# Local-attention masks built from 32x32 triangles and 32-row products, with three moves in the order of work

## The diff under test

The two 128x128 staircase matrices and the staircase of maxima are replaced. The mask inside a diagonal 32x32 square is added by products of 32 rows and 32 columns (an identity strip times the two triangles); the rest of the mask and the maxima by products of 32 rows, whose moving data holds the maxima in the first row of each strip of 32 and zeros or MASKED below. Maxima are kept in the order (row of the group, group), so that one DMA places them in four partitions. Of the four groups' weighted features of a block, the second group's now stand between the turn of the context and the output product of the block before. In the first step the values' product stands ahead of the query scores, the first logarithms are loaded from ScalarE's queue, the last store of logarithms is issued ahead of the last queries' stores, and the copy of norms to `g_base` is made earlier.

```diff
@@ -837,10 +837,10 @@
                 mask_q = sb("mask_q", [P, P], BF16, scope)
                 triangles = sb("triangles", [P, 2, STRIP], BF16, scope)
                 ident_strips = sb("ident_strips", [P, PER_G, STRIP], BF16, scope)
-                stair_own_l = sb("stair_own_l", [P, P], BF16, scope)
-                stair_prev_l = sb("stair_prev_l", [P, P], BF16, scope)
-
-                stair_r = sb("stair_r", [P, HEADS, 2, P], BF16, scope)
+
+
+                coarse_keys = sb("coarse_keys", [P, P], BF16, scope)
+                coarse_steps = sb("coarse_steps", [P, GROUPS, 2, P], BF16, scope)
 
                 gmask = sb("gmask", [P, 2, P], BF16, scope)
 
@@ -906,7 +906,7 @@
                     split_stored = [S(f"split_stored{i}") for i in range(2)]
                     log_product, log_kept, log_max = S("log_product"), S("log_kept"), S("log_max")
                     log_stored = [S(f"log_stored{i}") for i in range(2)]
-                    norm_product, chain, spread = S("norm_product"), S("chain"), S("spread")
+                    norm_product, norm_kept, chain, spread = S("norm_product"), S("norm_kept"), S("chain"), S("spread")
                     stage = {}
 
                     def k32(n):
@@ -954,23 +954,29 @@
                         for n in range(STAGES):
                             jobs = ((k_high_ready, 0, k_dram, (0,)), (k_low_ready, 1, k_dram, (1,)),
                                     (q_high_ready, 2, q_dram[0], (0, 1)), (q_low_ready, 3, q_dram[1], (0, 1)))
+                            def store_logs():
+                                sp.wait_ge(log_kept, (n + 1) * GROUPS)
+                                sp.dma_start(log_k[n, :, :, :], logs_of(n)).then_inc(log_stored[n % 2], 16)
+
                             for ready, part, dst, dups in jobs:
+                                if n == STAGES - 1 and part == 3:
+                                    store_logs()
                                 sp.wait_ge(ready, n + 1)
                                 for dup in dups:
                                     for q in range(2):
                                         sp.dma_start(dst[n, :, dup, :, q, :, :].rearrange("r d i t -> d r (i t)"),
                                                      split[q * P // 2:(q + 1) * P // 2, n % 2, part, :, :]
                                                      .rearrange("p i t -> p (i t)")).then_inc(split_stored[n % 2], 16)
-                            sp.wait_ge(log_kept, (n + 1) * GROUPS)
-                            sp.dma_start(log_k[n, :, :, :], logs_of(n)).then_inc(log_stored[n % 2], 16)
+                            if n < STAGES - 1:
+                                store_logs()
                         for par in range(2):
                             sp.wait_ge(split_stored[par], 16 * 12 * (STAGES // 2))
                             sp.wait_ge(log_stored[par], 16 * (STAGES // 2))
 
                     def on_gpsimd(pool):
                         zero = [(ident16[:, :], 0.0), (mask_q[:, :], 0.0), (triangles[:, :, :], 0.0), (ident_strips[:, :, :], 0.0),
-                                (stair_own_l[:, :], 1.0), (stair_prev_l[:, :], 1.0),
-                                (stair_r[:, :, :, :], 0.0), (gmask[:, 0, :], LOCAL_SHARE),
+                                (coarse_keys[:, :], 1.0),
+                                (coarse_steps[:, :, :, :], MASKED), (gmask[:, 0, :], LOCAL_SHARE),
                                 (gmask[:, 1, :], 1.0), (strip_head[:, :], 0.0),
                                 (row_max[:, :], 0.0), (unscale[:, :], 1.0 / WSCALE)]
                         for view, value in zero:
@@ -996,11 +1002,12 @@
                             select(ident_strips[strip_rows, :, :], ALU.not_equal, 1.0, 0, [[0, PER_G], [-1, STRIP]], 1)
                             select(triangles[strip_rows, 0, :], ALU.is_ge, MASKED, 0, [[1, STRIP]], -1)
                             select(triangles[strip_rows, 1, :], ALU.is_ge, MASKED, 0, [[-1, STRIP]], 1)
-
-                        select(stair_own_l[:, :], ALU.is_ge, 0.0, 0, [[1, P]], -1)
-                        select(stair_prev_l[:, :], ALU.is_ge, 0.0, P - 1, [[-1, P]], -1)
-                        select(stair_r[:, :, 0, :], ALU.not_equal, MASKED, -1, [[0, HEADS], [-1, P]], 1)
-                        select(stair_r[:, :, 1, :], ALU.not_equal, MASKED, -P, [[0, HEADS], [1, P]], 1)
+                            select(coarse_keys[strip_rows, :], ALU.is_ge, 0.0, -4 * STRIP - 1, [[-1, P]], STRIP)
+                            select(coarse_keys[strip_rows, :], ALU.is_ge, 1.0, -1, [[-1, P]], STRIP)
+                            for side, first_row in ((0, 1), (1, 4)):
+                                steps = coarse_steps[strip_rows, :, side, :]
+                                select(steps, ALU.is_ge, 0.0, first_row * STRIP, [[0, GROUPS], [1, P]], -STRIP)
+                                select(steps, ALU.is_ge, 0.0, (1 - first_row) * STRIP - 1, [[0, GROUPS], [-1, P]], STRIP)
 
                         select(gmask[:, 0, :], ALU.is_ge, 0.0, 0, [[1, P]], -1)
                         select(gmask[:, 1, :], ALU.is_gt, LOCAL_SHARE, 0, [[1, P]], -1)
@@ -1281,6 +1288,8 @@
                                     reciprocals(dve, n + 3 - TILES_B)
                                 normalise(dve, n + 2)
                             maxima(n, 0)
+                        dve.wait_ge(norm_product, STAGES)
+                        nc.vector.tensor_copy(g_base[:, :, :].rearrange("p n h -> p (n h)"), norm_bank()).then_inc(norm_kept, 1)
                         maxima(STAGES - 1, 1)
 
                         steps = [0]
@@ -1307,9 +1316,7 @@
                             nc.vector.tensor_scalar(neg_kmax[:, b * BLK_B:(b + 1) * BLK_B, :],
                                                     km[:, b:b + 1, :].broadcast_to([P, BLK_B, GROUPS]), -1.0, None,
                                                     ALU.mult)
-                        dve.wait_ge(norm_product, STAGES)
-                        nc.vector.tensor_copy(g_base[:, :, :].rearrange("p n h -> p (n h)"), norm_bank()).then_inc(chain, 1)
-                        dve.wait_ge(chain, steps[0] + 1)
+                        dve.wait_ge(norm_kept, 1)
                         dve.wait_ge(spread, 1)
                         for b in range(BATCH):
                             blks = slice(b * BLK_B, (b + 1) * BLK_B)
@@ -1397,7 +1404,7 @@
                         qf32 = sb("qf32", [P, 2, GROUPS, P], F32, scope)
                         qf_parts = [sb(f"qf_{part}", [P, 2, GROUPS, P], F16, scope) for part in ("high", "low")]
                         qf_high, qf_low = qf_parts
-                        neg_max = sb("neg_max", [P, GROUPS, PER_G], BF16, scope)
+                        neg_max = sb("neg_max", [P, PER_G, GROUPS], BF16, scope)
                         max_rows = sb("max_rows", [HEADS, P], BF16, scope)
                         lift_arg = sb("lift_arg", [P, HEADS], F32, scope)
                         lift_exp = sb("lift_exp", [P, 3, HEADS], F32, scope)
@@ -1520,12 +1527,12 @@
                                     tile, tokens = n // BLK_T, slice(n % BLK_T * P, (n % BLK_T + 1) * P)
                                     sp.dma_start(log_blk[:, :, :], log_k[tile, :, :, tokens]).then_inc(log_loaded, 16)
 
-                                for n in range(2):
-                                    load_logs(n)
-                                    load_queries_keys(n)
+                                load_queries_keys(0)
+                                load_queries_keys(1)
+                                load_logs(1)
                                 for n in range(NBLK):
                                     sp.wait_ge(max_rows_ready, n + 1)
-                                    sp.dma_start(stair_r[0:1, :, :, :], max_rows[:, :].unsqueeze(1).broadcast_to([HEADS, 2, P]))\
+                                    sp.dma_start(coarse_steps[0:P:STRIP, :, :, :], max_rows[:, :].unsqueeze(1).broadcast_to([HEADS, 2, P]))\
                                         .then_inc(max_placed, 16)
                                     load_queries_keys(n + 2)
                                     load_logs(n + 2)
@@ -1669,8 +1676,8 @@
                                                                  skip_group_check=True)
                                     m.then_inc(state_read, 1)
 
-                                def weighted(n, half, bank, weights, done, started):
-                                    for gi in range(GS):
+                                def weighted(n, half, bank, weights, done, started, share=range(GS)):
+                                    for gi in share:
                                         g = GS * half + gi
                                         for side in sides(n):
                                             at = (n - side) % RING
@@ -1682,11 +1689,12 @@
                                                                      start=(not started and side == 0),
```

(47 more changed lines are left out.)

## What the kernel has to compute

```python
mask = where((j <= i) & (j >= i - 128), 0, -10000)
q_prime, q_ls = features(q)          # exp(x_dash - diag - max over the features) + 1e-4
k_prime, k_ls = features(k)          # the maximum here is over all keys and features of a head
l_scores = q @ k.T * scale + mask    # local part
g_scores = q_prime @ k_prime.T * scale + mask
global_qk = where(g_scores <= 0, 0, g_scores)
global_out = q_prime @ cumsum(k_prime * v)
log_norm = logaddexp(logsumexp(l_scores), log(global_norm - sum(global_qk)) + q_ls + k_ls)
out = (softmax(l_scores - log_norm) - global_qk * g_prime_scale) @ v + global_out * g_prime_scale
y = out @ out_w.T + out_b
```

## Baseline

| what | value |
|---|---|
| median of 3 runs | 1150.77 us (1146.94 to 1150.81) |
| the profiled execution | 1151.29 us, span 1149.5 us |
| mean granted TensorE clock | 0.954 |
| PE (TensorE matmul) busy | 1028.5 us, 89% |
| PEld (weight load) busy | 677.5 us, 59% |
| DVE (VectorE) busy | 742.5 us, 65% |
| ACT (ScalarE) busy | 668.8 us, 58% |
| POOL (GpSimd) busy | 172.9 us, 15% |

### One profiled run, no edit

The page is one execution under the profiler, slowest core; times in us unless marked ns, Lnnn a source line. Parts: engine busy times, 40 slices in busy tenths (PEclk is TensorE's granted clock), DMA queues, the critical chain, the costliest instruction groups (busy, mean ns, idle before and its releaser), DMA issues. The chain is left out here.

```text
span 1149.5 us, 39643 instructions
## 1 busy us (share of the span) xinstructions
PE 1028.5 (89%) x17006; PEld 677.5 (59%) x17006; DVE 742.5 (65%) x1705; ACT 668.8 (58%) x1321; POOL 172.9 (15%) x193
## 2 busy tenths in 40 slices
PE   4999978999599999999999899999999996999983
PEld 2454434445267777777777677777777774454441
DVE  6286897996446565666656565666656655087696
ACT  4676867765354545545454545545454543686786
POOL 2200001322321111212112121212112110000000
PEclk9999979999659999999999999999999997999987
DMA  6000000555411111112111111112111100000112
GB/s 228 1 1 1 1 1 14 192 197 216 161 48 26 42 35 30 45 26 50 27 40 36 40 36 36 40 26 50 27 40 35 27 3 1 0 1 1 37 38 73
DMA packets 87005, 55.47 MB, mean 48 GB/s; under 512 B 54704, under 2 KB 79280, under 8 KB 85680
## 3 DMA queue, kind: packets, MB, share of 16 engines
q1 hardware_dynamic: 86832, 52.95, 15.2%
HBM read 27.50 MB, written 25.17 MB: 46 GB/s over the span
## 5 line engine op out<-in xcount | busy, mean ns | idle before, releaser
L1986 DVE TENSOR_TENSOR feats<-pair,gmask 128x1024 f32<-128x1024 f32 x120 | 147.0, 1225 | 146.9 <-PE pair L1652 146.9
L1870 ACT ACTIVATE probs<-pair 128x1024 f32<-128x1024 f32 x120 | 122.0, 1017 | 160.6 <-PE pair L1728 159.8
L1966 DVE TENSOR_REDUCE neg_max<-pair 128x4 bf16<-128x640 f32 (+1 forms) x128 | 103.8, 811 | 51.4 <-PE pair L1604 37.6
L360 PE MATMUL ffn_ps<-ffn_act,packed 128*128 128x512 f32 x192 | 101.8, 656 | 0.0
L1485 POOL TENSOR_TENSOR qf_low<-qf,qf_high 128x512 f16<-128x512 f32 x32 | 37.3, 1165 | 391.7 <-ACT qf_high L1855 391.7
L322 PE MATMUL ffn_ps<-xn_ch,packed 128*128 128x512 f32 x192 | 92.9, 606 | 0.0
L1652 PE MATMUL pair<-qf_high,kf_high 32*128 32x128 f16 x992 | 90.7, 216 | 1.2 <-DVE v_ext L1937 0.5
L1652 PE MATMUL pair<-qf_high,kf_low 32*128 32x128 f16 x992 | 90.5, 216 | 0.0
L1652 PE MATMUL pair<-qf_low,kf_high 32*128 32x128 f16 x992 | 90.5, 216 | 0.0
L1679 PE MATMUL ps_local<-probs,v_ext 128*32 128x128 f32 x1984 | 68.3, 278 | 8.6 <-ACT probs L1870 7.6
L1728 PE MATMUL pair<-q_high,k_mix 32*128 32x128 f16 x992 | 70.9, 218 | 0.0
(11 more groups left out here) (256 smaller groups left out, 2464.7 us busy)
## 6 DMA issues: line engine op xcount, KB each, us to landing
log_blk<-log_k SPq DMA_DIRECT2D x32, 256.0 KB, 2.9
x_tok<-L_attn_x_dram SPq DMA_DIRECT2D x8, 512.0 KB, 8.4
k_strips<-qk_split SPq DMA_DIRECT2D x32, 128.0 KB, 2.3
q_strips_high<-qk_split SPq DMA_DIRECT2D x32, 128.0 KB, 2.3
q_strips_low<-qk_split SPq DMA_DIRECT2D x32, 128.0 KB, 2.3
log_k<-ffn_yz SPq DMA_DIRECT2D x4, 1024.0 KB, 4.2
log_k<-ffn_y_next SPq DMA_DIRECT2D x4, 1024.0 KB, 4.2
k_mix<-k_strips SPq DMA_DIRECT2D x32, 128.0 KB, 2.8
```

The source lines that it names most:

```text
L360: nc.tensor.matmul(ps2[:, :], w2[:, k, :], act1[:, k, :], start=(k == 0), stop=(k == MCH - 1)).then_inc(l2_done, 1)
L1870: nc.scalar.activation(probs[:, g, :, :, :].rearrange("p h s q -> p (h s q)"), src.rearrange("p h s q -> p (h s q)"), ACT.Exp)\
L1966: nc.vector.tensor_reduce(neg_max[:, GS * half:GS * (half + 1), ROWS * rows:ROWS * (rows + 1)] .rearrange("p g b -> p b g"), pairs[Q_PAIR[ ...
L1986: m = nc.vector.tensor_tensor(feats[:, g, :, :, :].rearrange("p h s q -> p h (s q)"), src.rearrange("p h s q -> p h (s q)"), flat(gmask[:, ...
```

## Forecast, written ahead of the run

TensorE was taken to bound the kernel in the attention stage. Masks, weighted features and first step summed to 31 to 49 us, some taken back by ScalarE's and VectorE's round trips: 1112 us, range 1097 to 1130 us.

## On the chip

Run time went down by 1.4%.

The changed kernel takes 1134.83 us (median of 5 runs, 1125.51 to 1136.06); the kernel before took 1149.99 us beside it. The ratio is 0.986, with a 95% interval of 0.9824 to 0.9895: faster by 1.4%. One execution of a later run, more than 1.5% above the fastest of its kernel, is left out of that run's ratio.

What follows compares the result with a forecast made beforehand.

Steps and rivals of the forecast that it cites:

- the sum: Whole kernel: masks 22 to 30, weighted features 6 to 14, first step 3 to 5, together 31 to 49 us saved.
- The masks' saving in work: Attention stage, before the key products: small mask products need 0.36 us or less for 0.54 us, saving 22 to 30 us.
- The moved weighted features: Attention stage: filling the output product's wait saves 14 us, the third item gives back 0.2 us a step; net 6 to 14.
- The first step: Attention stage's start: values no longer stand behind the last query load and the last store starts sooner, saving 3 to 5 us.

## Review

### Why the prediction was wrong

The prediction was 1112 us, in a range of 1097 to 1130 us; 1134.83 us was measured. The direction was right. The main cause of the measured 1.4% is that the change shortens a step of the attention stage from 20.25 to 19.53 us at full clock, 0.72 us and some 20 us in all, and that in most executions TensorE is granted a lower clock, which takes some 10 us back.

- **The step that failed: the sum had no term for the granted clock.** It turned columns into time at the full clock. Ten executions of the changed kernel had a mean granted clock of 0.943 to 0.959, eight of them 0.950 or less, where the kernel before had 0.954 to 0.962, 0.960 in the median. The clock has two levels in the traces, full (2.4 GHz) and half (1.2 GHz), so a mean of 0.946 over 1133 us is 122 us at half clock (2 x 0.054 x 1133), and 0.960 over 1148 us is 92 us. The price can be read within the changed kernel, whose settled steps were equal in all its three traces: executions at 0.958 and 0.959 took 1125.5 and 1123.8 us, those at 0.946 to 0.948 took 1134.1 to 1136.1 us. At the clock of the kernel before, the changed kernel would thus have stood inside the range, but still 12 to 14 us above the 1112 us: at 0.958 to 0.960 the change saves some 22 to 26 us (1148 to 1150 us before), where the prediction's terms added up to 31 to 49 us.

- **With the staircases the clock comes back; why is open.** With the 128x128 staircase products put back in all items, and the other moves kept, the clock was 0.958 to 0.961 in all four executions, against 0.943 to 0.950 in the four of the changed kernel beside them; a full-clock step grew from 19.53 to 19.95 us, which is 12 us, and yet the kernel took 1136.3 us, 1 us more. So there the new masks' saving in work is given back almost whole. The masks alone do not set the clock: with all masks new and only the moves in the first step undone, four executions had 0.946 to 0.964. With staircases in the last two of four items a step took 19.63 us, the clock was 0.952 to 0.958, and the kernel took 1130.0 us; whether that is less than with all masks new is not shown, as the intervals overlap. Which property of the masks acts (32 rows of the array at a time, more and smaller products, shorter steps) was not isolated, and in the traces of either form, with the weighted features moved, the settled steps ran at full clock, but for one fall of 3.4 us with the staircases. The Trainium skill's page "TensorE: Matmul & The Clock Gate", section "What's actually happening", says that the array's clock is set to one of two levels by how busy the engine has been; the traces agree on the two levels (0.50 and 1.00 in the windows), and no run here shows what is counted as busy.

- **The masks' saving in work was also over-counted.** The prediction counted 0.13 us for the triangles and 0.23 us for the 32-row products, 0.36 us or less in place of 0.54 us, and so 0.18 to 0.24 us for each of four items a step, 22 to 30 us. The 32-row products took their 0.23 us, but the triangles 0.22 us: the eight start within 0.08 us, and the first 32-row product only 0.15 us after the last of them. So the pair takes 0.45 us, 0.09 us less than the staircase and not 0.18 us. With the weighted features at their old place the step fell by 0.54 us, 16 us in all, not 0.72 to 0.96 us; with them moved by 0.42 us, 12 us. The first and third items gave 0.20 us each, as counted, but by luck, with the features unmoved: behind other 32x32 products the triangles start 0.11 and 0.12 us sooner than the staircase did, which the count did not have. The second gave 0.10 us, as it starts behind a wait for ScalarE, and so did the third, 0.09 us, once the moved features let it wait for VectorE. The fourth gave nothing: behind full-height transposes the triangles start 0.09 us later than the staircase did. The Trainium skill's page "TensorEngine Tiling (Array Packing)", section "Key Properties", says that a change of tiling mode drains the engine; the start that is 0.09 us later agrees with that, and so do the 0.15 us between the last triangle and the first 32-row product.

- **The moved weighted features: the mechanism was right.** The prediction let the output product's wait of 0.47 us be filled and gave 0.2 us a step back at the third item, whose scores must not overwrite the sums before VectorE has read them. The wait went from 15.2 us over 32 products to 0.5 us over one, and the third item lost 0.23 us: the triangles started 0.06 us after VectorE's read ended. Between kernels with staircases the move shortens a step from 20.25 to 19.95 us, 9 us, inside the 6 to 14 us of the prediction. With the new masks it is 0.18 us a step, 5 us, because the third item then also loses the 0.12 us by which its triangles start sooner without it.

- **But the move is worth more than its step.** Undone, the kernel took 1150.7 us, 0.998 of the kernel before (0.9954 to 1.0014): all of the gain is gone. Its step accounts for 5 us, and at equal clock that is what is seen: executions at 0.948 took 1141 us, the changed kernel at 0.948 took 1135.8 us. The rest goes with the clock: 0.934 to 0.948 in nine executions, up to 1154 us at 0.934, all below the 0.954 to 0.962 of the kernel before. One trace of it, of an execution slower than those nine, shows the clock fall to half eleven times inside the stage, eight times within 0.6 us of the output product that has waited 0.47 us; the three traces of the changed kernel, which fills that wait, are at 1.00 from 360 to 900 us. That it is the wait, and not something else in the order of products, was not isolated.

- **The first step.** The prediction gave 3 to 5 us to the values' product ahead of the query scores and the earlier last store. Counted from the stage's first load, the first turn of features came after 11.2 to 11.5 us in three traces, against 13.5 us before: 2 us. Undoing these moves alone gave 1133.2 us, so no gain of theirs shows in the measured time.

Left open: no trace was taken of an execution of the changed kernel at 0.946, so where in it the half-clock time lies beyond the start of the stage is not shown. At 0.950 the half-clock stretch there was 41 us, against 24 us at 0.958.

### What to carry to other kernels

Where TensorE bounds a kernel, a rewrite of its products has two prices: the time at full clock, read from starts of successive rows, and the clock that is then granted. Read the mean clock of every execution and not only of the traced one, which here was 9 us better than the typical. Small products in place of full-height ones gained most where the products ahead of them had the same small form (0.20 us an item here), half of that behind a wait (0.10 us), and nothing behind full-height products; look what stands ahead of them. And before filling a wait, look which reader the work behind it will then run into.

### What the runs showed that was not expected

- Ten executions of one kernel spread from 1123.8 to 1136.1 us along their mean clock, 0.959 to 0.943, with equal settled steps of 19.53 us in the three that were traced.
- A wait of 0.47 us a step stood in a stage without a fall of the clock beside staircase masks (1.00 from 360 to 900 us before), and with eleven falls of 3.4 us each beside the 32-row masks, in the one trace taken; each cost 1.5 to 2.0 us.
- Triangles of 32x32 started before the 32x32 query scores ahead of them had finished: 0.14 us after sixteen products whose next neighbour otherwise started after 0.26 us.
